# Between two attentions: centring as one matrix product, the square root per chunk, and the first unit's projections in one PSUM bank each

**Profiler page.** How to read it: one execution, slowest core, us unless ns; L and a number is a source line. 1 busy time by engine, 2 the same in 40 slices (tenths; PEclk the granted TensorE clock), 3 DMA queues, 4 the chain that set the end, 5 groups by cost and what they waited for, 6 DMA issues and landing times.

```text
span 402.2 us, 5828 instructions
## 1 busy us (share of the span) xinstructions
PE 385.0 (96%) x1911; PEld 303.4 (75%) x1916; DVE 313.7 (78%) x699; ACT 276.1 (69%) x530; POOL 152.2 (38%) x205
## 2 busy tenths in 40 slices
PE   8899899999999999999998999999999999997994
PEld 3579896678788888888886888888877777645772
DVE  3798935779989988988998998999898174657745
ACT  1567665568788788888878888888877201557980
POOL 7200005485652754245325278668400000224015
PEclk9999998999999999999999999999999999999999
DMA  7990000000000000000000920000000000000002
GB/s 269 366 346 5 2 2 0 2 1 0 2 1 0 2 0 2 1 0 2 0 0 6 321 99 1 0 2 1 2 0 0 2 0 2 0 0 2 1 0 104
DMA packets 5263, 15.52 MB, mean 39 GB/s; under 512 B 690, under 2 KB 1906, under 8 KB 4978
## 3 DMA queue, kind: packets, MB, share of 16 engines
q1 hardware_dynamic: 4802, 14.19, 9.8%
q10 hardware_dynamic: 432, 0.97, 0.7%
HBM read 14.08 MB, written 1.08 MB: 38 GB/s over the span
## 4 chain that ended last, share of the span: by engine, by line
PE 81%; DVE 9%; ACT 4%; DMA 2%; issue 2%; POOLq 0%; POOL 0%; SPq 0%; ACTq 0%; DVEq 0%
PE ps L1167 13%; PE ps L1169 13%; PE ps L1168 13%; PE ps L1266 7%; DVE nmax_all L1634 3%; PE ps L1149 3%; PE ps L1151 3%; PE ps L1150 3%; PE ps L1050 3%; PE ps L1082 2%; PE ps L1089 2%; PE ps L907 2%; DMA xq<-laid_x_queries 2%; PE ps L1016 2%; PE ps L992 2%
## 5 line engine op out<-in xcount | busy, mean ns | idle before, releaser
L1634 DVE TENSOR_REDUCE nmax_all<-ps 128x1 f32<-128x1024 f32 x128 | 156.2, 1221 | 18.8 <-PE ps L1169 18.1
L780 ACT ACTIVATE exps<-ps,nmax_all 128x1024 bf16<-128x1024 f32 x128 | 142.6, 1114 | 35.1 <-DVE diag_all L1639 34.0
L1167 PE MATMUL ps<-qT_hi,kT_hi 128*128 128x512 f32 x256 | 103.0, 402 | 0.4 <-ACT exps L780 0.4
L1169 PE MATMUL ps<-qT_hi,kT_lo 128*128 128x512 f32 x256 | 100.8, 394 | 0.0
L1168 PE MATMUL ps<-qT_lo,kT_hi 128*128 128x512 f32 x256 | 100.4, 392 | 0.0
L1169 PEld LDWEIGHTS ps<-qT_hi,kT_lo 128*128 128x128 f32 x256 | 48.0, 188 | 10.9
L1167 PEld LDWEIGHTS ps<-qT_hi,kT_hi 128*128 128x128 f32 x256 | 48.1, 188 | 10.6 <-ACT exps L780 3.0
L1168 PEld LDWEIGHTS ps<-qT_lo,kT_hi 128*128 128x128 f32 x256 | 48.1, 188 | 7.4 <-issue 0.2
L525 POOL CAST qT_hi<-xq 128x341 fp32r<-128x341 f32 (+1 forms) x45 | 21.1, 468 | 85.6 <-ACT xq L762 84.3
L527 POOL TENSOR_TENSOR qT_lo<-xq,qT_hi 128x341 fp32r<-128x341 f32 (+1 forms) x45 | 41.6, 925 | 3.6
L1639 DVE CUSTOM_DVE_ANT_0 diag_junk<-ps,ident 128x128 f32<-128x128 f32 x128 | 35.8, 280 | 0.0
(11 more groups left out here) (230 smaller groups left out, 662.1 us busy)
## 6 DMA issues: line engine op xcount, KB each, us to landing
xs_first<-a_store SPq DMA_DIRECT2D x4, 512.0 KB, 5.7
xs_second<-a_store SPq DMA_DIRECT2D x4, 512.0 KB, 9.3
wqkv<-laid_qkv_weights SPq DMA_DIRECT2D x1, 1536.0 KB, 6.7
wvT<-laid_qkv_weights_T SPq DMA_DIRECT2D x1, 1536.0 KB, 10.0
xq<-laid_x_queries SPq DMA_DIRECT2D x2, 512.0 KB, 6.4
xk<-laid_x_keys SPq DMA_DIRECT2D x2, 512.0 KB, 7.9
x<-in_x SPq DMA_DIRECT2D x1, 1024.0 KB, 12.9
w<-in_L_ffn_W SPq DMA_DIRECT2D x1, 1024.0 KB
```

Source lines behind the costliest of these rows:

```text
L780: a.activation(exps[:, n % 2, :], slot(score_slot(col)), ACT.Exp, bias=nmax_all[:, col:col + 1], accum_out=sum_all[:, col:col + 1]).then_i ...
L1167: mm(tgt, keys_hi, qT_hi[:, u % 2, at], start=True, stop=False)
L1169: last = mm(tgt, keys_lo, qT_hi[:, u % 2, at], start=False, stop=True)
L1634: v.tensor_reduce(nmax_all[:, col:col + 1], slot(place), AX_X, ALU.max, negate=True)\
```

**Starting point.**

| what | value |
|---|---|
| median of 3 runs | 403.71 us |
| profiled execution: its own time / its span | 403.98 us / 402.2 us |
| PE, DVE, ACT, POOL busy | 96%, 78%, 69%, 38% of the span |
| last evicted tile of the first attention ends (ACT L693) | 57.84 us |
| first residual of image 0 complete (DVE L1543 x3) | 63.67 us |
| first mean product of the layer norm starts | 65.31 us |
| first score product of the second attention starts (in the chain) | 82.09 us |
| one unit of 8 tiles behind it | about 14.4 us |

**Reference program.**

```python
x = x + _L0_conv_ref(_gn(x), ...)      # ends in: batch norm over (0, 2, 3), * gamma + beta, relu
t = _to_tokens(x)                      # 2 x 1024 tokens of 128 channels
t = t + _L1_attn_ref(_ln_t(t), Wqkv, bqkv, W0, b0)
t = t + _L1_ffn_ref(_ln_t(t), ...)

def _ln_t(v, eps=1e-05):
    m = jnp.mean(v, axis=-1, keepdims=True)
    s = jnp.var(v, axis=-1, keepdims=True)
    return (v - m) / jnp.sqrt(s + eps)

def _L1_attn_ref(x, Wqkv, bqkv, W0, b0):
    qkv = x @ Wqkv + bqkv
    q, k, v = jnp.reshape(qkv, (3, b, n, d, h))
    score = jnp.einsum('bnqh,btqh->bnth', q, k) * d ** (-0.5)
    attn = jax.nn.softmax(score, axis=1)
    av = jnp.einsum('bnnh,bnqh->bnqh', attn, v)
    return av.reshape(b, n, d * h) @ W0 + b0
```

**Modification.**

- A matrix `centre_w` (identity minus 1/128) makes the centred values of a chunk in one product (`centred_product`). ScalarE squares chunks 0 and 1 straight from PSUM, and VectorE copies the centred values out of PSUM.
- Chunks 0 and 1 have a root and a reciprocal each, not one for both.
- ScalarE takes the batch norm's root before any fold eviction, and one fold eviction stands ahead of the ReLU and five behind it (before: two and four). Fold products 4 and 5 go to banks 4 and 5 and no longer wait for fold evictions.
- The first unit's queries and keys go to one bank for each third (0 to 5); a third is evicted once its product is done. The queries use weights scaled beforehand on GpSimd (`wq_first`). The query remainder comes from VectorE, third by third, not in one piece from GpSimd.
- The ten `keep_warm` products behind the first unit's projections (2 + 2 + 6) are gone. The root of chunks 2 and 3 stays ahead of the loading of the Exp table; its reciprocal follows the first tile's maximum.
- The means of W2's outputs, one reduction of 128x2048 on VectorE before the second attention, become eight reductions of 128x256, one behind the maximum of each tile of unit 1.

```diff
-        FOLD_AT = (6, 7, 1, 2, 6, 7)
+        FOLD_AT = (6, 7, 1, 2, 4, 5)
-        LN_PARTS = [((0, 1), (2, 3)), ((0, 1), (2, 3)), ((0, 1), (2,), (3,))]
+        LN_PARTS = [((0,), (1,), (2, 3)), ((0, 1), (2, 3)), ((0, 1), (2,), (3,))]
-        FIRST_QUERIES, FIRST_KEYS, FIRST_SCORES = 0, 1, 2
+        FIRST_SCORES = 2
+        FIRST_BANK = {"query": (0, 1, 2), "key": (3, 4, 5)}
...
+            g.tensor_scalar(centre_w[:, :], ident[:, :], -1.0 / C, None, ALU.add).then_inc(centre_made, 1)
...
+            g.tensor_scalar(wq_first[:, :, :], wqkv[:, 0, :, :], SCORE_SCALE, None, ALU.mult).then_inc(wq_first_ready, 1)
...
-            def first_queries_remainder():
-
-                pool.wait_ge(q_full, 3)
-                g.tensor_tensor(qT_lo[:, 0, :], queries_full, qT_hi[:, 0, :].bitcast(F32), ALU.subtract)\
-                    .then_inc(q_split, 1)
...
                 if u == 0:
 
-                    pool.wait_ge(LN[0]["rstd"], 2)
+                    pool.wait_ge(LN[0]["rstd"], 3)
                     lay_diagonal(0, 2)
                     lay_diagonal(0, 3)
                     split_tokens(1, 0, HW)
...
-            take_folded(0)
-            take_folded(1)
             act.wait_ge(bn_stats, 1)
             a.activation(st[:, 26:27], st[:, 25:26], ACT.Sqrt, bias=norm_eps[:, :]).then_inc(bn_root, 1)
+            take_folded(0)
...
-            for n in range(2, FOLD_BANKS):
+            for n in range(1, FOLD_BANKS):
                 take_folded(n)
...
-            square(0, 0)
-            square(0, 1)
+            def square_centred(c, n):
+
+                act.wait_ge(LN[0]["mean"], c + 1)
+                a.activation(squares[:, c * 512:(c + 1) * 512], bank(n), ACT.Square).then_inc(LN[0]["square"], 1)
+
+            square_centred(0, 3)
+            square_centred(1, 6)
             root(0, 0, 7)
+            root(0, 1, 0)
...
+            def first_queries(r):
+
+                lo, hi, j, _ = groups(0, 0)[r]
+                act.wait_ge(first_ps, r + 1)
+                a.activation(qT_hi[:, 0, lo:hi], bank(FIRST_BANK["query"][r], 0, hi - lo), ACT.Identity,
+                             bias=bqkv_q[:, j, 0:1]).then_inc(q_hi, 1)
...
                 if n >= 4:
-                    pe.wait_ge(f_m_sb, n - 3)
+                    pe.wait_ge(cx_sb, CONV_TILES + n - 6)
...
+            def centred_product(c, n):
+
+                mm(bank(n), centre_w[:, :], x1[:, c * 512:(c + 1) * 512], start=True, stop=True)\
+                    .then_inc(LN[0]["mean"], 1)
...
-            channel_means(0, 0, x1, "mean", 3)
-            channel_means(0, 1, x1, "mean", 4)
-            pe.wait_ge(f_m_sb, 6)
-            variances(0, 0, 7, 0)
-            variances(0, 0, 7, 1)
-            pe.wait_ge(x1_ready, 6)
-            channel_means(0, 2, x1, "mean", 5)
-            pe.wait_ge(LN[0]["centred"], 2)
-            pe.wait_ge(LN[0]["diagonal"], 1)
-            spread(0, 0, 3)
+            centred_product(0, 3)
+            pe.wait_ge(f_m_sb, 2)
+            centred_product(1, 6)
+            variances(0, 0, 7, 0)
+            pe.wait_ge(b2_centred, 1)
+            variances(0, 1, 0, 1)
+            pe.wait_ge(x1_ready, 6)
+            pe.wait_ge(LN[0]["centred"], 2)
+            centred_product(2, 6)
+            pe.wait_ge(LN[0]["diagonal"], 1)
+            spread(0, 0, 7)
+            pe.wait_ge(f_m_sb, 6)
             pe.wait_ge(LN[0]["diagonal"], 2)
             spread(0, 1, 4)
+            centred_product(3, 5)
...
-            pe.wait_ge(wqkv_in, 16)
+            pe.wait_ge(wq_first_ready, 1)
             pe.wait_ge(LN[0]["out"], 1)
-            pe.wait_ge(b2_centred, 1)
-            project_first(0, FIRST_QUERIES)
-            channel_means(0, 3, x1, "mean", 6)
+            pe.wait_ge(LN[0]["sqrt"], 2)
+            project_first(0, FIRST_BANK["query"], wq_first)
             pe.wait_ge(LN[0]["out"], 2)
-            project_first(1, FIRST_KEYS)
-            pe.wait_ge(LN[0]["sqrt"], 1)
-            variances(0, 1, 7, 2)
-            variances(0, 1, 7, 3)
+            project_first(1, FIRST_BANK["key"], wqkv[:, 0, :, :])
             pe.wait_ge(LN[0]["centred"], 4)
-            keep_warm(5, 2)
-            pe.wait_ge(q_full, 2)
-            keep_warm(5, 2)
-            pe.wait_ge(k_hi, 2)
-            keep_warm(5, 6)
-            pe.wait_ge(LN[0]["sqrt"], 2)
+            variances(0, 2, 7, 2)
+            variances(0, 2, 7, 3)
...
-            centre(0, 0, x1, 3)
             first_residual(1, 2)
-            centre(0, 1, x1, 4)
+            take_centred(0, 3)
+            take_centred(1, 6)
             reciprocals(0, 0)
             lay_diagonal(0, 0, LN[0]["diagonal"])
+            reciprocals(0, 1)
             lay_diagonal(0, 1, LN[0]["diagonal"])
-            normalise(0, 0, 3, xn)
+            normalise(0, 0, 7, xn)
+            take_centred(2, 6)
             normalise(0, 1, 4, xn)
-            centre(0, 2, x1, 5)
-            centre(0, 3, x1, 6)
-            dve.wait_ge(ffn_in, 64)
-            v.tensor_reduce(w2_mean[:, :, :], w2[:, :, :, :], AX_X, ALU.add).then_inc(w2_mean_ready, 1)
+            take_centred(3, 5)
...
                     maximum(u, n)
+                    if (u, n) == (0, 0):
+                        reciprocals(0, 2)
+                    if u == 1:
+                        output_means(n)
```

More of the change, by code:

```diff
@@ L117, in build @@
         mean_w = sb("mean_w", [P, P])
+        centre_w = sb("centre_w", [P, P])
         group_w = sb("group_w", [P, P])
@@ L142, in build @@
         wqk_lo = sb("wqk_lo", [P, 2, 3, D], F32R)
+        wq_first = sb("wq_first", [P, 3, D])
         w0 = sb("w0", [P, HEADS, D])
@@ L285, in build @@
             "wqk_rounded", "wqk_ready", "xqk_rounded", "xqk_ready"))
-        bq_ready = sem("bq_ready")
+        bq_ready, wq_first_ready = sem("bq_ready"), sem("wq_first_ready")
         a_exp, a_sum, a3_ready, aT_ps, aT_sb = (sem(n) for n in ("a_exp", "a_sum", "a3_ready", "aT_ps", "aT_sb"))
@@ L299, in build @@
         late_square = sem("late_square")
+        centre_made = sem("centre_made")
         last_diagonal = sem("last_diagonal")
         out_ready = [sem(f"out_ready{c}") for c in range(4)]
-        LN_PARTS = [((0, 1), (2, 3)), ((0, 1), (2, 3)), ((0, 1), (2,), (3,))]
+        LN_PARTS = [((0,), (1,), (2, 3)), ((0, 1), (2, 3)), ((0, 1), (2,), (3,))]
         WIDE = 64
@@ L397, in queries_split, with queries_full_at @@
         def queries_split(u):
-            return 3 * u + 1
+            return 3 * u + 3
+        def queries_full_at(u, r):
+            return 3 * (u - 1) + r + 1
         SUMS_SLOT = (3, 2)
@@ L488, in _ @@
             g.tensor_scalar(bqkv_q[:, :, :], bqkv[:, :, :], SCORE_SCALE, None, ALU.mult).then_inc(bq_ready, 1)
+            pool.wait_ge(wqkv_in, 16)
+            g.tensor_scalar(wq_first[:, :, :], wqkv[:, 0, :, :], SCORE_SCALE, None, ALU.mult).then_inc(wq_first_ready, 1)
             pool.wait_ge(bn_aff, 1)
@@ L523, in queries_remainder @@
                     at = slice(GROUP_AT[r], GROUP_AT[r + 1])
-                    pool.wait_ge(q_full, 3 * u + r + 1)
+                    pool.wait_ge(q_full, queries_full_at(u, r))
                     g.tensor_copy(qT_hi[:, u % 2, at], queries_full[:, at]).then_inc(q_hi, 1)
@@ L549, in _ @@
                     queries_remainder(u)
-                else:
-                    first_queries_remainder()
                 if ROUNDED_FROM <= u + 1 < UNITS:
@@ L563, in _ @@
                     pool.wait_ge(ffn_in, 64)
-                    pool.wait_ge(w2_mean_ready, 2)
+                    pool.wait_ge(w2_mean_ready, E + 1)
                     for e in range(E):
@@ L731, in root, with first_keys @@
                     .then_inc(LN[k]["sqrt"], 1)
-            square(0, 0)
-            square(0, 1)
+            def square_centred(c, n):
[3 more added lines that the diff above has]
+            square_centred(1, 6)
             root(0, 0, 7)
+            root(0, 1, 0)
             act.wait_ge(bq_ready, 1)
[L739 to L753, removed]
+            def first_queries(r):
[3 more added lines that the diff above has]
+                             bias=bqkv_q[:, j, 0:1]).then_inc(q_hi, 1)
+            def first_keys(r):
+                lo, hi, j, _ = groups(1, 0)[r]
+                act.wait_ge(first_ps, r + 4)
+                a.activation(kT_hi[:, 0, lo:hi], bank(FIRST_BANK["key"][r], 0, hi - lo), ACT.Identity,
+                             bias=bqkv[:, j, 0:1]).then_inc(k_hi, 1)
             def take_queries_piece(u, r):
@@ L759, in take_queries_piece @@
                 act.wait_ge(piece_ps, PIECE_AT["query", u, r] + 1)
-                act.wait_ge(q_split, queries_split(u - 1) if u == 1 else queries_split(u - 2) + r + 1)
+                if u >= 2:
+                    act.wait_ge(q_split, queries_split(u - 2) + r + 1)
+                else:
+                    act.wait_ge(LN[0]["centred"], 4)
                 a.activation(queries_full[:, lo:hi], place, ACT.Identity,
@@ L796, in take_rows @@
```

(88 more changed lines are left out.)

**After the run.** The edit saved 1.1% of the run time.

The kernel takes 399.25 us (median of 4, 399.10 to 399.49) against 403.32 us before (median of 4, 402.61 to 403.78): a ratio of 0.9889, interval 0.9864 to 0.9914. The profiled execution took 399.49 us, its span 397.8 us (before: 403.98 and 402.2 us). The last tile of the first attention was evicted at about the same place of both traces (from 57.36 us before, from 57.58 us after), so times behind it can be compared with a shift of 0.2 us. The executions of the kernel before fall into two groups 1.1 us apart (here 402.61 and 402.94 us against 403.71 and 403.78 us), so the median of 403.32 us lies between them, and the one that was profiled (403.98 us) belongs to the longer ones.

The account below looks back on a forecast made before the run. No engine was full between the attentions, where a chain crossed four engines; PE bounded the units behind. 3.6 us from the stretch plus 1.0 us from its start made 4.6 us, net 3.9 us: 399.8 us, range 398.0 to 402.0 us.

Parts of the forecast that it names:

- The start: First centred product between the attentions: 1.0 us earlier, as PE stops waiting for fold evictions and the batch root comes earlier.
- TensorE's own work: First product to first score: almost only PE's work left, 13.2 us against 16.8 us before, 3.6 us less.
- the old projections: First unit's six projections ahead of the first score: 3.4 us instead of 3.9 us.
- the centring and the remainders run beside TensorE: Ahead of the first score: centring, reciprocals and remainders run beside PE; remainders of the thirds end before the late variances.
- The ten fillers: Products ahead of the first score, counted as 2.10 us of the chain from first mean product to first score.
- What is given back: Losses after the first score, put at 0.7 us: output means in unit 1 and possibly delayed split weights of unit 2.
- The means of W2's outputs, moved into unit 1: In unit 1, eight reductions of about 2.7 us put VectorE behind; PE waits for a slot, 0.5 to 1 us.
- GpSimd's late diagonals: On GpSimd, now behind the first maximum; may delay unit 2's split weights a little, no size given.
- The other side: Ahead of the scores, clock falls to about 0.70 for 13.2 us, costing 5.7 us; time near 405.5 us.

**Why the prediction was right, and where its terms were off.**

399.8 us was forecast, in a range of 398.0 to 402.0 us; 399.25 us was measured. The main cause of the gain is that between the two attentions TensorE, which bounds the units behind, hardly waits any more: its first score starts 5.4 us earlier in the chain of waits (76.65 instead of 82.09 us), and 4.4 us of that reach the last tile. The stretch from the last tile of the first attention to the start of the first score instruction takes 18.64 us instead of 24.44 us (this start, as the timeline has it, overlaps the piece before it in the chain). Of these 5.80 us, 1.8 us are idle time (0.34 instead of 2.10 us), 2.1 us are fillers (products that nothing reads) that only covered a wait, about 1.4 us are work ahead of the first centred product that ran at a lowered clock before, and about 0.5 us are shorter work. Four parts of the change were undone alone on the chip, and none of them makes the gain by itself.

That the forecast gain of 3.9 us met the 4.07 us of the medians so closely is partly luck. Two of the forecast's terms erred in opposite directions (points 1 and 5), and the median before, 403.32 us, is a mixture: executions in which the clock seems not to have fallen took 402.39 to 402.94 us, which leaves a gain of 3.1 to 3.7 us, and most others 403.65 to 403.98 us, a gain of 4.4 to 4.7 us. The profiled pair belongs to the second kind (4.49 us).

1. **The start.** The prediction put the first centred product 1.0 us earlier. It came 2.0 us earlier (63.17 instead of 65.15 us), 2.2 us against the last tile of the first attention. This was the mis-sized term. It counted the idle time of that place and the earlier batch root, and not that the clock there (0.70 between 59.3 and 62.9 us before) would come back. Of the 2.2 us, 0.8 us are the earlier start of fold products 4 and 5 (1.73 instead of 2.52 us behind the start of that tile's eviction) and 1.4 us that they and the fillers behind them run at 1.00 (3.86 instead of 5.27 us). With the fold waits and the late batch root put back alone, TensorE idled for 0.75 us, its granted clock fell to 0.50 (the 1.2 GHz level) from 62 to 64 us, and the kernel took 400.80 us, 1.55 us more than the changed one. Four of its five executions showed a mean clock of 0.994 or 0.995 and took 400.79 to 401.14 us; one, at 0.997, took 399.83 us. The Trainium skill, "TensorE: Matmul & The Clock Gate", Part 1, says that the window in which the chip watches activity runs freely and that the point of a transition therefore varies; that one of five executions kept its clock fits this, but no run shows the window.

2. **TensorE's own work.** The stretch from the first product to the first score was put at 13.2 us against 16.8 us, 3.6 us less. The timelines give 13.05 us (63.17 to 76.22 us) and 16.65 us (65.15 to 81.80 us): 3.60 us. Adding up TensorE's pieces worked because the new order leaves it nearly no idle time; the only wait that the trace names there is 0.23 us, for the first square. (The 3.9 us for the old projections doubled the longer of their two pieces; the chain before has 1.94 and 1.73 us, 3.67 us. The sum does not use it.) The parts that bought this: with the first unit's queries evicted twice after all three thirds, their remainder left to GpSimd and the keys taken only after all thirds, the kernel took 400.81 us, 1.56 us more; with the mean subtracted on VectorE again it took 399.84 us, 0.59 us more; with the means of W2's outputs reduced in one piece on VectorE ahead of the first scores again 399.54 us, 0.29 us more. At the first maximum these three parts, with that of point 1, make 1.56 + 0.55 + 0.63 + 1.84 = 4.58 us of 5.67 us. The remaining 1.1 us belong to what was not undone alone, the root for each chunk and the order of the products among it, and to what the parts do together; how they divide stays open.

3. **That the centring and the remainders run beside TensorE** held: from 65.35 us to the first score the chain of the changed kernel has pieces of TensorE alone, and the last key remainder ends at 75.48 us, ahead of the late variances. It holds for the centring because of the one-product form: with the mean subtracted on VectorE again, the subtraction stood in the chain for 0.61 us and the kernel lost 0.59 us. The first square, at the start of the stretch, still held TensorE for the 0.23 us of point 2, behind ScalarE's fold evictions, which ran until 64.8 us.

4. **The ten fillers** were named as 2.10 us in the chain, but taking them out is not what made the gain. Taken out of the kernel before alone they moved nothing (403.19 us beside 403.77 us, ratio 0.9995, 0.9974 to 1.0015): the scores waited for the key remainders on VectorE. Those 2.1 us are saved because the remainders end earlier in the changed kernel.

5. **What is given back** was put at 0.7 us and measured at 1.0 us, with the shares the wrong way round. The means of W2's outputs, moved into unit 1, were to cost 0.5 to 1 us: VectorE did lose 1.2 us there, but TensorE, which fills three score slots in turn, lost only about 0.3 us. GpSimd's late diagonals "may delay unit 2's split weights a little": the delay cost 0.77 us, the larger part. With this split moved ahead of the diagonals, into 6.9 us in which GpSimd was idle, the kernel took 398.41 us, 0.84 us less than the changed one.

6. **The other side**, a clock that falls behind the missing fillers (405.5 us), did not come: the granted clock was 1.00 in every window from 57 to 78 us. With a wait of 1.30 us ahead of the first score, which the doubled query evictions made, it still stayed at 1.00 in the execution profiled. In the kernel before without fillers, where TensorE was idle for 1.62 of the 2.44 us up to 81.82 us, it fell to 0.50 for the three windows from 82 to 85 us, and two of ten executions took over 405 us. The changed kernel leaves no such gap; that this is what kept the clock up is argued from these traces, not tested.

**What to carry to other kernels.**

A lowered clock in a row of the kernel before need not stay when the order changes: ask which wait stands ahead of it, and count the clock's return to the change that removes the wait (here about 1.1 us at the end of the kernel). To size a stretch that will have one full engine, add up this engine's pieces; to find what is given back, follow each moved instruction to the next one in its queue that another engine waits for, and measure the spare time there (here 2.6 us on GpSimd before the change, from 93.2 to 95.8 us, all used up). Fillers in a chain can stand for a wait and not for work, as the ten did here: what has to go is the thing that they wait for.

**What the runs showed of the hardware.**

VectorE's scaling of 16 elements per partition in SBUF took 1.46 us in the kernel before and 0.17 us when the W2 means were put back in front of the changed kernel (0.21 us in the changed kernel itself, behind unit 1). Timeline of the kernel before:

```profile
77.92 2.35 POOL L517 TENSOR_TENSOR qT_lo<-xq,qT_hi 128x1024 fp32r<-128x1024 f32 x1 [0.19 <-ACT xq L745]
78.85 1.46 DVE L1600 TENSOR_SCALAR w_mean<-w_mean 128x16 f32<-128x16 f32 x1
```

It ends at 80.31 us, 0.04 us behind GpSimd's instruction (80.27 us), so it seems to have waited for that; in the kernel before without fillers the two lie in the same way (1.45 us). The Trainium skill, "SBUF — State Buffer", "Who interferes with whom", names an exclusive pair of ports that GpSimd shares with those VectorE instructions that can use both pairs, `tensor_scalar` among them where its operands allow it, and says that the second to issue blocks until the first ends; these rows agree. In the kernel before without fillers this instruction stands in the chain ahead of the key remainders. With GpSimd's remainder gone from that place the wait is gone too, also where the W2 means were put back in front alone, so what that run measured (0.29 us) is probably less than the W2 means cost in the kernel before, and this wait of about 1.3 us is one place where the parts of the change work together. No run set the two instructions against each other by themselves.

TensorE's clock fell to 0.50 behind a wait of 0.65 to 0.75 us that followed narrow products (3 and 8 columns), in all three profiled executions that have this wait: the kernel before, the same without fillers, and the changed kernel with the fold waits put back. It stayed at 1.00 behind a wait of 0.76 us that followed wide products (512 columns; the kernel with the mean subtracted on VectorE) and behind one of 1.30 us that followed products of 342 columns (the kernel with the doubled query evictions), in one profiled execution each, and at the same narrow products with no wait behind them. So in these traces neither the length of the wait nor the narrow products decide alone.
